# A graph network layer whose convolution runs by interpolation points: weights at ±1 and ±2 from products with multiples of the identity

### Which function is being tuned?

```python
def reference(x, adj, ...):                       # x (32, 256, 128), adj (32, 256, 256), float32
    x = layernorm(x + L0(x, adj))
    return layernorm(x + L1(x, adj))

def L0(x, mask):                                  # d = 128
    xc = transpose(x, (0, 2, 1))
    h = relu(bn1(conv1d(xc, conv1_w)))            # one tap
    h = bn2(conv1d(h, conv2_w, pad=8))            # conv2_w is (128, 128, 17): 17 taps
    x_conv = transpose(relu(h + xc), (0, 2, 1))
    s = x @ w_se.T + b_se                         # three columns
    dist = sq[:, :, None] + sq[:, None, :] - 2.0 * einsum('bnd,bmd->bnm', s, s)
    msg = relu(x @ w_msg.T + b_msg)
    x_nmp = einsum('bnm,bmd->bnd', exp(-dist) * mask, msg)
    gi = concatenate([x_conv, x_nmp]) @ w_ih.T + b_ih
    gh = x @ w_hh.T + b_hh
    r, z = sigmoid(gi_r + gh_r), sigmoid(gi_z + gh_z)
    n = tanh(gi_n + r * gh_n)
    return (1.0 - z) * n + z * x

def L1(x, adj):
    h = (1.0 + eps) * x + einsum('bnm,bmd->bnd', adj, x)
    return relu(h @ W1 + b1) @ W2 + b2            # 128 -> 256 -> 128
```

### Which lines change?

The blocks at ±1 and ±2 are no longer formed by VectorE and turned after that. For each group of four taps TensorE multiplies each tap's block by a pair of multiples of the identity (±1, ±2, 4, ±8) side by side and adds the four products in PSUM, so that the two turned blocks stand there at once. VectorE writes these multiples. The blocks at ±1/2 are formed by VectorE alone, and they, infinity and the gates are turned by transposes. TensorE's subtractions and ScalarE's second copies go; VectorE subtracts the high part instead. The order of the work up to the first gates is new on every engine. In every pair ScalarE's copy of the aggregate stands ahead of the second layer norm's output, and in even pairs the two halves of the split for infinity stand earlier.

```diff
-    W16 = 4
-    FIRST = {minus(0): 0, plus(0): 8, minus(1): 12, plus(1): 16, minus(2): 20, plus(2): 24, INF: 28}
+    UNIT, W16, DOUBLE, HALVED, INF_TAPS = 0, 8, 9, 17, 28
     FROM_CONV, FROM_NMP, FROM_X = range(3)
-    GATE = {FROM_X: 5, FROM_NMP: 32, FROM_CONV: 35}
+    GATE = {FROM_X: 25, FROM_NMP: 32, FROM_CONV: 35}
+    def point_block(v, g):
+        if g == 4:
+            return W16
+        if v == INF:
+            return INF_TAPS + g
+        return (UNIT, DOUBLE, HALVED)[v // 2] + 2 * g + (1 if v % 2 == 0 else 0)
...
-        u_nat = [tile[:, k, :].rearrange("o (i g) -> o i g", g=4) for tile in (hidden, expd, amask) for k in range(2)]
-        tap_parts = [[tile[:, k, :].rearrange("o (i g) -> o i g", g=4) for k in range(2)] for tile in adjT]
+        u_nat = [amask[:, k, :].rearrange("o (i g) -> o i g", g=4) for k in range(2)]
+        tap_even, tap_odd = (adjT[1][:, k, :].rearrange("o (i g) -> o i g", g=4) for k in range(2))
...
+        mix_x1 = x1[:].rearrange("c t f -> c (t f)")
+        mix = ((yT[:, P:3 * P], yT[:, 0:2 * P], yT[:, P:3 * P], yT[:, 0:2 * P]),
+               (yT[:, P:3 * P], u[:, 0:2 * P], mix_x1[:, 0:2 * P], mix_x1[:, 2 * P:4 * P]))
...
-        WAVES = [(CV, 0, 4), (GNH, 4, 4), (GR, 8, 4), (GZ, 12, 4), (GR, 16, 4), (GZ, 20, 4), (GR, 24, 4),
-                 (A1, 28, 4), (GR, 32, 3), (A1, 35, 3)]
+        WAVES = [(DA, UNIT, 4), (CV, W16, 1), (DB, UNIT + 4, 4), (A1, DOUBLE, 4), (GZ, DOUBLE + 4, 4),
+                 (GZ, HALVED, 4), (GR, HALVED + 4, 4), (GZ, GATE[FROM_X], 3), (GR, INF_TAPS, 4),
+                 (A1, GATE[FROM_NMP], 3), (GR, GATE[FROM_CONV], 3)]
...
-            taps = conv2_nat[:, :, 0:16].rearrange("o i (g b) -> o i g b", b=4)
-            pool.wait_ge(quarters, 1)
-            pool.tensor_tensor(half_odd, taps[:, :, :, 1], quarter3, ALU.add).then_inc(half_terms, 1)
-            pool.tensor_tensor(half_even, taps[:, :, :, 0], quarter2, ALU.add).then_inc(half_terms, 1)
...
-            def copy_rest(n):
-                bank, first, blocks = WAVES[n]
-                act.wait_ge(w_rest, n + 1)
-                act.activation(w_lo[:, first:first + blocks, :], ps[:, bank, 0:blocks * P], ACT.Copy)\
-                    .then_inc(w_split, 1)
-            taps = conv2_nat[:, :, 0:16].rearrange("o i (g b) -> o i g b", b=4)
-            act.wait_ge(conv2_loaded, 16)
-            act.activation(quarter3, taps[:, :, :, 3], ACT.Copy, scale=0.25)
-            act.activation(quarter2, taps[:, :, :, 2], ACT.Copy, scale=0.25).then_inc(quarters, 1)
...
                 if ahead is not None:
                     v_first(ahead, 1)
                     xn_first(i)
                     gate_hidden(i)
                 else:
-                    if i >= 1:
-                        gate_hidden(i)
+                    gate_hidden(i)
+                    if i == 0:
+                        copy_wave(8)
+                    if even:
+                        v_first(q, 3)
                     xn_first(i)
                 if i == 0:
-                    copy_rest(9)
-                if even:
-                    v_first(q, 3)
+                    copy_wave(9)
+                    copy_wave(10)
+                if 1 <= i < PAIRS - 1:
+                    agg_first(i)
                 if i >= 2:
                     ln2_apply(i - 2, i)
...
+            def split_wave(n):
+                bank, first, blocks = WAVES[n]
+                dve.wait_ge(w_hi_ready, n + 1)
+                dve.tensor_tensor(w_lo[:, first:first + blocks, :], ps[:, bank, 0:blocks * P],
+                                  w_hi[:, first:first + blocks, :].bitcast(F32), ALU.subtract).then_inc(w_split, 1)
...
+            dve.wait_ge(ident_ready, 1)
+            for at, c in ((0, -1.0), (P, 1.0), (2 * P, 1.0)):
+                ins = dve.tensor_scalar(yT[:, at:at + P], ident[:], c, None, ALU.mult)
+            ins.then_inc(mix_ready, 1)
+            for tile, at, c in ((u, 0, -2.0), (u, P, 2.0)):
+                dve.tensor_scalar(tile[:, at:at + P], ident[:], c, None, ALU.mult)
+            for at, c in ((0, 4.0), (P, 4.0), (2 * P, -8.0), (3 * P, 8.0)):
+                ins = dve.tensor_scalar(mix_x1[:, at:at + P], ident[:], c, None, ALU.mult)
+            ins.then_inc(mix_ready, 1)
+            taps = conv2_nat[:, :, 0:16].rearrange("o i (g b) -> o i g b", b=4)
             dve.wait_ge(conv2_loaded, 16)
-            weight_parts(0)
+            dve.scalar_tensor_tensor(tap_even, taps[:, :, :, 2], 0.25, taps[:, :, :, 0], ALU.mult, ALU.add)
+            dve.scalar_tensor_tensor(tap_odd, taps[:, :, :, 3], 0.25, taps[:, :, :, 1],
+                                     ALU.mult, ALU.add).then_inc(tap_terms, 1)
             dve.wait_ge(conv1_hi_ready, 1)
             dve.tensor_tensor(conv1_lo[:], ps[:, GZ, 0:P], conv1_hi[:].bitcast(F32), ALU.subtract)\
                 .then_inc(conv1_split, 1)
-            weights_at(minus(0))
             split_x(0)
             dve.wait_ge(cols_ready, 1)
             bn = cols[:, 0:8].rearrange("c (n k) -> c n k", n=2)
             dve.tensor_scalar(bn_t[:], bn[:, :, 0], BN_EPS, None, ALU.add).then_inc(bn_var, 1)
-            weights_at(plus(0))
+            split_wave(0)
...
-            weight_parts(1)
+            dve.wait_ge(tap_terms, 1)
+            for k, alpha in enumerate((-0.5, 0.5)):
+                ins = dve.scalar_tensor_tensor(u_nat[k], tap_odd, alpha, tap_even, ALU.mult, ALU.add)
+            ins.then_inc(u_ready, 1)
+            split_wave(1)
             v_unit_first(0)
             v_unit_last(0)
+            split_wave(2)
+            v_second(0, 0)
+            v_differences(0)
             message_out(0)
-            v_second(0, 0)
-            weights_at(minus(1))
-            weights_at(plus(1))
+            v_other(0, 1)
+            split_wave(3)
+            v_second(0, 1)
+            split_wave(4)
             split_x(2)
-            v_differences(0)
-            v_other(0, 1)
-            v_second(0, 1)
+            v_other(0, 2)
+            conv_pair(0, 0)
+            conv_sum(0, 0)
             message_out(1)
-            conv_pair(0, 0)
-            v_other(0, 2)
+            v_second(0, 2)
...
+                if i == 0:
+                    conv_pair(0, 1)
+                    split_wave(6)
+                    split_wave(7)
                 if head(i) is not None:
                     split_x(head(i))
-                if i == 0:
-                    v_second(0, 2)
-                if even:
+                if even and i >= 1:
                     conv_pair(q, 1)
                 elif ahead is not None:
                     conv_pair(ahead, 0)
...
                 if even:
                     v_infinite(q)
                     conv_sum(q, 1)
+                    if i == 0:
+                        split_wave(8)
+                    v_second(q, 3)
                     if q + 1 < QUADS:
                         v_unit_first(q + 1)
                     conv_pair(q, 2)
                     xn_second(i)
-                    v_second(q, 3)
+                    if i == 0:
+                        split_wave(9)
+                        split_wave(10)
                     conv_sum(q, 2)
                     if i >= 1:
...
                     block_ = first + k
-                    v = next((v for v in FIRST if FIRST[v] <= block_ < FIRST[v] + 4), None)
                     if block_ == W16:
                         natural = conv2_nat[:, :, TAPS - 1]
-                    elif v == INF:
-                        natural = conv2_nat[:, :, 4 * (block_ - FIRST[INF]) + 3]
-                    elif v is not None:
-                        natural = u_nat[v][:, :, block_ - FIRST[v]]
+                    elif INF_TAPS <= block_ < INF_TAPS + 4:
+                        natural = conv2_nat[:, :, 4 * (block_ - INF_TAPS) + 3]
+                    elif HALVED <= block_ < HALVED + 8:
+                        natural = u_nat[(block_ - HALVED) % 2][:, :, (block_ - HALVED) // 2]
                     else:
                         source = next(f for f in GATE if GATE[f] <= block_ < GATE[f] + 3)
                         g = block_ - GATE[source]
                         natural = hh_nat[:, g, :] if source == FROM_X else ih_nat[:, g, source * D:(source + 1) * D]
-                    ins = pe.matmul(ps[:, bank, k * P:(k + 1) * P], natural, ident[:], start=(k == 0), stop=True,
-                                    skip_group_check=True)
+                    ins = pe.transpose(ps[:, bank, k * P:(k + 1) * P], natural, ident[:])
                 ins.then_inc(w_turned, 1)
-            def subtract_first(n):
-                bank, first, blocks = WAVES[n]
-                pe.wait_ge(w_hi_ready, n + 1)
-                pe.matmul(ps[:, bank, 0:blocks * P], neg_ident[:], w_hi[:, first:first + blocks, :],
-                          start=False, stop=True, skip_group_check=True).then_inc(w_rest, 1)
+            def mix_wave(n, a, groups):
+                bank, first, _ = WAVES[n]
```

(122 more changed lines are left out.)

32 lines of the change are left out of this document (removed).

### Where does the old version spend its time?

How to read it: one execution, slowest core, us unless ns; L and a number is a source line. 1 busy time by engine, 2 the same in 40 slices (tenths; PEclk the granted TensorE clock), 3 DMA queues, 4 the chain that set the end, 5 groups by cost and what they waited for, 6 DMA issues and landing times.

```text
span 475.7 us, 7291 instructions
## 1 busy us (share of the span) xinstructions
PE 424.1 (89%) x2512; PEld 371.6 (78%) x2512; DVE 336.4 (71%) x722; ACT 274.1 (58%) x517; POOL 129.6 (27%) x318
## 2 busy tenths in 40 slices
PE   3788688999999999999999999999999998997872
PEld 2678677988888979797979788888889797975652
DVE  3854357679786888689776976797868876865434
ACT  4534345657566566666675657575665655544523
POOL 5532001314141405050323314141415050512022
PEclk9989799999999999999999999999999999997978
DMA  8500100202020102010020202010101010000001
GB/s 214 195 2 1 50 19 1 66 1 66 23 67 24 68 22 68 22 64 27 23 68 22 68 1 79 11 45 23 44 23 45 22 47 22 2 22 1 22 1 44
DMA packets 14921, 19.47 MB, mean 41 GB/s; under 512 B 1011, under 2 KB 10630, under 8 KB 14758
## 3 DMA queue, kind: packets, MB, share of 16 engines
q1 hardware_dynamic: 14590, 17.77, 11.3%
q10 hardware_dynamic: 168, 1.12, 0.7%
q0 software_dynamic: 128, 0.13, 0.5%
HBM read 14.82 MB, written 4.19 MB: 40 GB/s over the span
## 4 chain that ended last, share of the span: by engine, by line
PE 56%; DVE 23%; ACT 10%; issue 5%; POOL 4%; DMA 1%; DVEq 0%; POOLq 0%; ACTq 0%
PE ps L1158 10%; PE ps L1159 9%; PE ps L1160 9%; PE ps L1368 6%; POOL d L526 3%; PE ps L1425 3%; PE ps L1230 2%; PE ps L1335 2%; DVE v_t L879 2%; PE ps L1324 2%; DVE yc L912 2%; PE ps L1385 2%; PE ps L1415 2%; DVE amask L948 2%; ACT expd L590 2%
## 5 line engine op out<-in xcount | busy, mean ns | idle before, releaser
L1158 PE MATMUL ps<-v_hi,w_hi 128*128 128x256 f32 x272 | 83.2, 306 | 15.9 <-DVE v_lo L884 12.3
L526 POOL TENSOR_TENSOR d<-xT,n_t 128x512 f32<-128x512 f32 x15 | 22.9, 1526 | 232.9 <-ACT n_t L643 232.9
L1159 PE MATMUL ps<-v_lo,w_hi 128*128 128x256 f32 x272 | 79.4, 292 | 0.0
L1160 PE MATMUL ps<-v_hi,w_lo 128*128 128x256 f32 x272 | 79.0, 291 | 0.0
L1158 PEld LDWEIGHTS ps<-v_hi,w_hi 128*128 128x128 f32 x272 | 53.1, 195 | 23.0 <-DVE v_lo L884 14.0
L1159 PEld LDWEIGHTS ps<-v_lo,w_hi 128*128 128x128 f32 x272 | 53.3, 196 | 0.4
L1160 PEld LDWEIGHTS ps<-v_hi,w_lo 128*128 128x128 f32 x272 | 53.4, 196 | 0.0
L912 DVE SCALAR_TENSOR_TENSOR yc<-m_pm,ls,yc 128x512 f32<-128x512 f32 x48 | 34.8, 765 | 0.0
L1425 PE MATMUL ps<-gin,hidden 128*128 128x128 f32 x256 | 33.1, 285 | 0.9 <-ACT hidden L664 0.8
L1425 PEld LDWEIGHTS ps<-gin,hidden 128*128 128x128 f32 x256 | 31.5, 200 | 1.9 <-ACT hidden L664 1.8
L1368 PE MATMUL ps<-adjT,x 128*128 128x256 f32 x128 | 30.3, 380 | 1.0 <-DVE late L1016 1.0
(11 more groups left out here) (183 smaller groups left out, 1138.4 us busy)
## 6 DMA issues: line engine op xcount, KB each, us to landing
adj_nat<-in_adj_dram SPq DMA_DIRECT2D x16, 512.0 KB, 3.2
x_nat<-in_x_dram SPq DMA_DIRECT2D x16, 256.0 KB, 2.6
out_dram<-late SPq DMA_DIRECT2D x15, 256.0 KB, 2.2
late<-in_L_gnn_conv_w_dram ACTq DMA_DIRECT2D x1, 1088.0 KB, 5.4
ih_nat<-in_L_gnn_w_ih_dram SPq DMA_DIRECT2D x1, 384.0 KB, 10.1
gin<-in_L_gnn_W_dram SPq DMA_DIRECT2D x2, 128.0 KB, 8.0
out_dram<-late SPq DMA_DIRECT2D x2, 128.0 KB, 1.7
hh_nat<-in_L_gnn_w_hh_dram SPq DMA_DIRECT2D x1, 192.0 KB, 9.0
```

The costliest lines, as they stand in the source:

```text
L526: pool.tensor_tensor(d[:], xT[i % T_RING][:], n_t[:], ALU.subtract).then_inc(d_ready, 1)
L1158: pe.matmul(dst, w_hi[:, block_, :], moving_hi, start=start, stop=False)
L1159: pe.matmul(dst, w_hi[:, block_, :], moving_lo, start=False, stop=False)
L1160: return pe.matmul(dst, w_lo[:, block_, :], moving_hi, start=False, stop=stop)
```

### How long did it take before?

| | before |
|---|---|
| time of three runs | 477.21, 475.4, 473.82 us (median 475.4) |
| profiled execution | 477.46 us, span 475.7 us |
| busy, share of the span | TensorE 424.1 us (89%), VectorE 336.4 (71%), ScalarE 274.1 (58%), GpSimd 129.6 (27%) |
| mean granted clock | 0.966 |

### What happened to the run time?

Run time went down by 4.0%.

The change makes the kernel faster: 455.87 us (median of four runs, 454.59 to 456.03) beside 474.61 us for the kernel before (472.39 to 477.21). The ratio is 0.9597, with a 95% interval of 0.9543 to 0.9651; that is 18.7 us less. The prediction said 461 us, within 451 to 469.

The account below looks back on a forecast made before the run. TensorE was taken to bound the kernel, busy about 96% of the time in the steady pairs. 475.4 less 9 us (first stage) and 5 us (steady pairs) gave 461.4 us; 461 us was predicted, range 451 to 469.

Parts of the forecast that it names:

- the front: Ahead of the first gates: less TensorE work, fewer waits and less time at the lower clock, about 9 us less.
- the steady pairs: TensorE's waits for infinity's v_lo (7.7 us) and ahead of the aggregate's product (3.7 us): together 5 us less.
- 2 us of work: Before the first gates: TensorE's own work shrinks by about 2 us, dearer products against dropped subtractions and cheaper transposes.
- 5 of waits: Before the first gates: 5 us gone of TensorE's waits (2.28, 3.59, 1.74 us among others) on late ScalarE copies.
- 3 of clock: Before the first gates: 3 us gone of the time at the lower clock that follows the waits.
- ScalarE's lost second copies: Before the first gates: ScalarE loses the copies of rests to VectorE, which drops most weight sums; reason for 5 us.
- the 2 us forecast: Steady pairs: removing the 7.7 us wait for infinity's v_lo gives perhaps 2 us, as the next product waits for h_lo.
- The other move: Steady pairs: the aggregate's copy, ahead of the layer norm's output, removes nearly all of a 3.7 us TensorE wait.
- The way to the slower side: Ahead of the first point: strided products take twice as long (32 us), moved VectorE work delays gates: 482 us; slower 0.03.

### Why was the prediction right, and where a step missed?

**The main cause.** The kernel got 18.7 us faster mostly because each engine's list of work ahead of the first pair's gates has a new order, in which TensorE hardly waits: from the load (8.7 and 8.8 us) to the first turned y its idle time fell from 14.4 us (72.0 less 57.6 busy) to 4.8 us (57.06 less 52.22). With TensorE's subtractions, ScalarE's second copies and the two-pass turns all put back, but in the new order, the kernel still ran at 0.9655 of the time before, of which the moves inside the pairs (ScalarE's copy of the aggregate and the split for infinity, earlier) explain 0.987. And in the old order a single copy of ScalarE, that of the high part for ±1/2, put ahead of the exponential and the copies of x together with the subtraction that follows it, brought 5.7 us by the ratio (471.1 beside 477.4 us). What isn't shown is the order entirely by itself. The run with everything put back still had the new products, which cost about 3 us in the new order, and VectorE's forming of the blocks at ±1/2 without GpSimd, which brought 3.2 us in the old order. If these two carry over, they cancel, and about 10 us are left for the order. The moves inside the pairs are worth another 6.3 us, the transposes and the split together some 3.

**The time.** 461 us was said, 455.9 measured. The direction and the two places (the front, and the steady pairs) were right; the front was too small by 6 us: 9 us said, 14.9 in the trace. One of these 6 was lost in the adding up, since the terms named for the front (2 us of work, 5 of waits, 3 of clock) make 10.

**TensorE's own work and the clock in the front.** The prediction priced the new products at 16 us in place of 10, and subtractions and transposes at 8 us less, a net 2 us. The products took 16.1 us. The busy time ahead of the first y was 57.6 us before and 52.2 after, 5.4 us less. Most of it is the clock. The kernel before had two stretches at half the full clock there: fifteen point products took 3.13 and 3.34 us, which take 1.85 at full clock (43.09 to 44.94 us), and the turns of the adjacency with the six gate products behind them took 3.53 us, 2.33 in the kernel after. That is about 4 us, for which 3 had been said (the second stretch stands behind the 3.6 us gap, and behind it in every run that kept the gap; the place of the first varied from run to run and is partly luck); the kernel after had a granted clock of 1.00 all the way. About 1.4 us are left as less work, for which 2 had been said. These two terms held within a microsecond.

**The waits: the mis-sized term.** "I take 5 us of the waits as gone" was the step that missed: 9.6 us went. Three gaps had been priced (2.3, 3.6 and 1.7 us, 7.6 in all) out of 14.4 us of idle time, and cut to 5 without a reason given. All three went whole, and the smaller waits fell from 6.8 to 4.8 us together. The trace fits this: the new order brings the first copies of all three point pairs, and the sums behind them, ahead of the first pair, and VectorE has its low part of ±1/2 at 39.6 us after, and at 51.9 before.

**Why the waits went.** The prediction gave ScalarE's lost second copies, and a VectorE freed of the weight sums, as the reason. That was the lesser part. The split by VectorE, put alone into the old order, brought 4.7 us, of which 3.6 by the first y; up to there TensorE was busy for 3.5 us less (54.1 us) and idle for as long as before (14.3 us), with a wait of 3.4 us for v_lo and one of 2.3 us for VectorE's own w_lo. In the new order, putting TensorE's subtractions and ScalarE's copies back cost about 1 us (0.9655 against 0.963). And a VectorE that forms all the weights itself made the new order faster, not slower (452.8 us). What held TensorE wasn't how much ScalarE had to do, it was busy for 5.0, 4.5 and 2.2 us in three stretches of 10, but behind what the copy stood in its list: the sum that it copies was there 10.4 us before the copy ran.

**The steady pairs.** 5 us were said, 6.7 measured in the trace, and the moves alone gave 6.3 by the ratio. The wait of 7.7 us for v_lo went, and the second network's product then waited for h_lo, about 1.0 us in six even pairs, as forecast. It was asked rightly whether the next input would be there: VectorE works up to h_lo without a gap, so of 1.2 us per even pair the larger part came back as the next wait, and less was left of it than the 2 us forecast (7.7 less 6.6 us). The other move took the 0.6 us of each odd pair, 3.7 us in all, as forecast. Of the 6.7 us, 5.1 are idle time; 1.6 are busy time of the same 2198 matmul passes, and why these took less wasn't taken apart. The two moves were not run one by one.

**The way to the slower side** was that the strided products would take twice as long as a pass shows. They didn't: a pass over 256 columns with weights at a stride takes 0.22 us (16 of them 3.55 us, from 22.04 to 25.59 us). They are still a cost. With VectorE forming the weights in the new order the kernel took 452.8 us, below the change as made; the first point product started 6.4 us sooner, of which 1.8 were left at the first y. That the other lists stood as they were for a slower start would explain it, but whether a list made for this forming would keep more wasn't tried.

**The transposes.** By the records, a turn as a transpose takes 0.65 us for four strided blocks and 0.82 for six contiguous ones, where two passes took 2.02 for four and 0.83 for three. The Trainium skill, "TensorE: Matmul & The Clock Gate", in its section Terms, calls the transposing mode four times faster for FP32. Measured here against two-pass products it is 3.1 times for strided blocks by the records, and 4.3 times by when the next product starts (0.41 us after the start at 38.21 us; in the kernel before 1.78 us after the start at 18.97 us); for contiguous ones it is 2 times either way. Turned in two passes again, the first y came 5.2 us later and the kernel took 459.0 us.

### What carries over to other kernels?

When TensorE waits on an engine that isn't busy, look at what stands in front of the needed entry in that engine's list before taking work off it: here one moved copy was worth 5.7 us in the old order, where ten removed ones, with TensorE's ten subtractions, were worth 4.7; in the new order eleven of each were worth about 1. Price a new way to compute something against the same order of work, since a rewrite moves both, and the new order can carry the gain that the new arithmetic gets the credit for. When a wait is removed, add up when the next product's input will be ready; the wait that follows is the bound of the gain.

### What did the runs show of the hardware?

**Half speed at a granted clock of 1.00.** In the first microseconds TensorE's instructions take twice as long though the row of the granted clock reads 1.00. In the kernel after, the turn of x at 7.34 us took 1.06 us and that at 14.21 us 0.60; the first wave of the new products took 5.4 us, where the same 16 passes later take 3.55. That is 1.9 us which no term of the prediction held; the kernel before had its slow start too, but less work in it (its first convolution took 1.41 us, the second 0.80). With VectorE forming the weights, and TensorE waiting 1.5 us for them, it lasted to about 15.9 us. What ends it isn't shown by these runs.

**GpSimd slows VectorE.** VectorE's two combinations of taps for ±2 took 3.46 us while GpSimd added blocks of 512 elements; the same two took 1.81 us in the old order with those additions taken from GpSimd (which was still at another subtraction for 0.7 of them), and the like two for ±1/2 took 1.28 us in the kernel after. Three small steps of the batch norm took 1.50, 1.44 and 0.16 us, the first two exactly while GpSimd added, and 0.15, 0.16 and 0.16 after. The Trainium skill, "GPSIMD Engine Reference", section Specifications, says that GpSimd's SBUF interface is shared with VectorE and contended by VectorE's instructions with two SBUF inputs; the traces agree, as all of these instructions read two inputs from SBUF. VectorE and GpSimd before, then VectorE with GpSimd's additions gone, then VectorE in the kernel after:

```profile
22.92 3.46 DVE L837 SCALAR_TENSOR_TENSOR expd<-adjT 128x512 f32<-128x512 f32 x2
```

```profile
24.09 1.73 POOL L511 TENSOR_TENSOR amask<-d,u 128x512 f32<-128x512 f32 x1
```

```profile
21.51 1.81 DVE L819 SCALAR_TENSOR_TENSOR expd<-adjT 128x512 f32<-128x512 f32 x2
```

```profile
16.70 1.28 DVE L1013 SCALAR_TENSOR_TENSOR amask<-adjT 128x512 f32<-128x512 f32 x2
```

**Stretches at the lower clock vary between executions.** The mean granted clock of the kernel before lay between 0.961 and 0.981 in its runs, with times from 478.7 to 473.5 us in one series. A few stretches at 0.50 of full speed, 1.2 GHz, go with that difference: the profiled execution before had one from about 31 to 34 us, and the one with only the moves inside the pairs, whose front is the same, from about 17 to 20 us instead. So a step of 3 us needs several executions, or a place in the trace ahead of which they don't fall.
